# Attention over 1444 positions in eight cores: the score pass that finds row maxima, in four 361-column blocks reduced two at a time instead of three blocks reduced one at a time

**Profile.** The page is one execution under the profiler, slowest core; times in us unless marked ns, Lnnn a source line. Parts: engine busy times, 40 slices in busy tenths (PEclk is TensorE's granted clock), DMA queues, the critical chain, the costliest instruction groups (busy, mean ns, idle before and its releaser), DMA issues. The chain is left out here.

```text
span 667.6 us, 12945 instructions; the slowest of 8 cores (662.5 to 667.6 us)
## 1 busy us (share of the span) xinstructions
PE 601.0 (90%) x4841; PEld 288.5 (43%) x4841; DVE 495.0 (74%) x1529; ACT 388.1 (58%) x580; POOL 24.7 (4%) x53
## 2 busy tenths in 40 slices
PE   6367999999999999999999999999986798499776
PEld 2233344444444444444444444434433344288546
DVE  2869898988989989899898998988710434399441
ACT  4456466666666666666666666666695064188420
POOL 3200000000000000000000000000000023000000
PEclk9758699999999999999999999999999599799967
DMA  6684524325234053251431623300000411221000
GB/s 166 162 194 83 141 46 132 72 79 138 51 92 115 27 137 71 70 124 30 111 77 48 146 65 91 84 4 5 4 5 4 114 34 42 75 78 69 1 0 4
DMA packets 28200, 49.94 MB, mean 75 GB/s; under 512 B 12998, under 2 KB 19594, under 8 KB 26202
## 3 DMA queue, kind: packets, MB, share of 16 engines
q1 hardware_dynamic: 27482, 48.82, 29.4%
q10 hardware_dynamic: 656, 0.29, 0.3%
HBM read 41.78 MB, written 6.07 MB: 72 GB/s over the span
## 5 line engine op out<-in xcount | busy, mean ns | idle before, releaser
L762 DVE CUSTOM_DVE_ANT_0 p_bank<-p_bank,strip 121x484 f32<-121x484 f32 (+2 forms) x576 | 362.3, 690 | 41.8 <-PE p_bank L440 41.8
L645 ACT ACTIVATE work<-p_bank 121x968 f32<-121x968 f32 x192 | 187.7, 978 | 154.9 <-PE p_bank L469 135.0
L440 PE MATMUL p_bank<-keys,queries 72*121 72x484 bf16 (+2 forms) x576 | 171.6, 399 | 10.1 <-DVE tops L762 6.8
L460 PE MATMUL p_bank<-queries,keys 111*121 111x484 bf16 (+2 forms) x576 | 154.5, 376 | 4.1 <-ACT work L645 4.0
L486 PE MATMUL p_bank<-work,values 121*32 121x361 f32 (+1 forms) x1536 | 153.1, 469 | 0.0
L440 PEld LDWEIGHTS p_bank<-keys,queries 72*121 72x121 bf16 (+1 forms) x576 | 65.8, 137 | 145.3 <-DVE tops L762 110.5
L647 ACT ACTIVATE work<-p_bank 121x476 f32<-121x476 f32 x192 | 107.9, 562 | 0.0
L460 PEld LDWEIGHTS p_bank<-queries,keys 111*121 111x121 bf16 (+1 forms) x576 | 68.5, 133 | 77.9 <-ACT work L645 32.9
L762 DVE DVE_READ_ACCUMULATOR2_ANT tops<- 121x1 f32 (+1 forms) x576 | 81.1, 141 | 0.0
L469 PE MATMUL p_bank<-band,turn_in 108*32 108x284 bf16 (+13 forms) x1088 | 59.1, 254 | 0.0
L469 PEld LDWEIGHTS p_bank<-band,turn_in 108*32 108x32 bf16 (+1 forms) x1088 | 21.4, 93 | 50.6 <-issue 50.6
(11 more groups left out here) (240 smaller groups left out, 409.0 us busy)
## 6 DMA issues: line engine op xcount, KB each, us to landing
strip<-in_line SPq DMA_DIRECT2D x16, 1311.6 KB
queries<-d_qp SPq DMA_DIRECT2D x15, 203.1 KB
keys<-d_kp SPq DMA_DIRECT2D x15, 203.1 KB
t_krows<-d_kc SPq DMA_DIRECT2D x14, 203.1 KB
t_cbias<-in_cross_line SPq DMA_DIRECT2D x4, 564.1 KB
d_step<-step_rows SPq DMA_DIRECT2D x12, 135.4 KB
keys<-d_step SPq DMA_DIRECT2D x16, 101.5 KB
w<-in_w SPq DMA_DIRECT2D x6, 256.0 KB, 11.8
```

Of the source, the lines that this page charges most:

```text
L440: nc.tensor.matmul(a_ps[0:rows, n % A_BANKS, 0:w], m.queries[j][0:NPROD, KT * t:KT * t + rows], m.keys[j][0:NPROD, CH * c:CH * c + w], sta ...
L460: far = nc.tensor.matmul(b_ps[0:rows, c, 0:CW[c]], m.keys[j][0:ROWS, KT * t:KT * t + rows], m.queries[j][0:ROWS, CH * c:CH * c + CW[c]], s ...
L645: nc.scalar.activation(out[:, 0:CH * LOW].rearrange("p (c x) -> p c x", c=LOW), b_ps[0:rows, 0:LOW, 0:CH], ACT.Exp).then_inc(low_exp, 1)
L762: nc.vector.tensor_tensor_reduce(out=block_ps, in0=block_ps, in1=m.strip[i][0:rows, x0:x0 + w], scale=1.0, scalar=-3e38, op0=ALU.add, op1= ...
```

**Starting point.**

- median of 3 runs: 671.79 us (669.72 to 674.21)
- the profiled execution: 669.48 us; span of its slowest core 667.6 us
- TensorE busy: 601.0 us, 90% of the span
- VectorE busy: 495.0 us, 74%
- ScalarE busy: 388.1 us, 58%
- from 100 to 132 us, a stretch of the loop over heads: TensorE 31.80 of 32.00 us, VectorE 28.82, ScalarE 20.69, granted clock 1.00
- from 60 to 80 us, first passes ahead of the loop: TensorE 17.92 of 20.00 us, VectorE 17.21, granted clock 0.57
- VectorE's add and maximum, all blocks: 576 operations, 362.3 us, 690 ns each, and 576 reads of the accumulator of 141 ns
- starts of three such operations in one tile: 219.08, 219.66 and 220.28 us
- first-pass matmuls: 576, 171.6 us, 399 ns each

**Task.**

```python
def _rel_bias(emb, qlen, klen):
    rp = jnp.arange(klen)[None, :] - jnp.arange(qlen)[:, None]
    bucket = jnp.where(rp < 0, jnp.minimum(-rp, MD - 1), jnp.minimum(rp, MD - 1) + MD)
    return emb[bucket].transpose(2, 0, 1)

def _mha(xq, xkv, w_in, b_in, w_out, b_out, bias):
    ...
    scores = jnp.einsum('bhqd,bhkd->bhqk', q, k) / jnp.sqrt(jnp.asarray(hd, xq.dtype))
    scores = scores + bias[None]                # 16 heads x 1444 x 1444 on each core
    attn = jax.nn.softmax(scores, axis=-1)      # needs the maximum of each row of scores
    out = jnp.einsum('bhqk,bhkd->bhqd', attn, v)
    ...
```

**Change tried.** The first pass of a tile is four matmuls of 361 columns, each in a bank of its own, where it was three of 484, 484 and 476. VectorE takes two banks with one operation over 2 x 361 elements, so there are two reductions in a tile instead of three, and two partial maxima in place of three. The four banks are now two pairs: a tile's first pair always lies in banks 0 and 1, its second in banks 2 and 3. TensorE waits once per pair, until the pair of two pairs earlier is reduced, and VectorE waits until both matmuls of a pair are done. The counts in the waits and the places of six interleaved steps (`LAST_ATTENTION`) follow the new number of blocks; `A_EACH`, worked out from `NA`, becomes 4.

```diff
--- before.py
+++ after.py
@@ -50,7 +50,10 @@
 DTS = dict(fp32=mybir.dt.float32, bf16=mybir.dt.bfloat16)
 GROUP = 4
 SLOTS = 4
-NA = NT * NC
+FC = 4
+PAIR = 2
+NA = NT * FC
+NM = NA // PAIR
 A_BANKS = 4
 B_BANKS = NC
 LOW = 2
@@ -60,7 +63,7 @@
 O_DMAS = NQ + 1
 CLEN = QC + Q
 
-LAST_ATTENTION = (8, 12, 16, 20, 24, 28)
+LAST_ATTENTION = (10, 16, 21, 26, 32, 37)
 DECODER_TENSOR = (8, 10, 11, 12, 13, 17, 18, 20, 21) + (22,) * 4 + (23,) * 4
 DECODER_SCALAR = (8,) + (14,) * 3 + (15,) * 3 + (16,) * 3 + (17,) * 3 + (18,) * 3 + (19, 19, 22)
 KSLOTS = 5
@@ -204,7 +207,7 @@
         x_in = [sem(f"x_in{c}") for c in range(NC)]
         qk_st, first_in = sem("qk_st"), sem("first_in")
         n1 = Norm(nc, ctx, m, "n1", "d_n1s", "d_n1b")
-        tops = [sb(f"tops{i}", [KT, NT, NC], fp32) for i in range(2)]
+        tops = [sb(f"tops{i}", [KT, NT, PAIR], fp32) for i in range(2)]
         shift, shift_rest = sb("shift", [KT, NT], fp32), sb("shift_rest", [KT, NT], fp32)
         pieces = sb("pieces", [128, 3, 32], bf16)
         turned = [sb(f"turned{i}", [128, 3, 32], bf16) for i in range(2)]
@@ -300,7 +303,7 @@
 
 
             place_shift(0)
-            sp.wait_ge(maxed, NA)
+            sp.wait_ge(maxed, NM)
             load_strip(sp, m, 2)
             for h in range(1, SLOTS):
                 if h > 1:
@@ -320,7 +323,7 @@
                     step_group_stores(sp, m, u + 2)
                 if u + 3 < H:
 
-                    sp.wait_ge(maxed, NA * (u + 2))
+                    sp.wait_ge(maxed, NM * (u + 2))
                     load_strip(sp, m, u + 3)
                 if 2 <= u < 2 + LATE_PIECES:
                     at = early + LATE_WIDTH * (u - 2)
@@ -380,7 +383,7 @@
             def decoder():
 
                 pe.wait_ge(n1.normed, 1)
-                pe.wait_ge(maxed, NA * H)
+                pe.wait_ge(maxed, NM * H)
                 pe.wait_ge(self_in, 64)
                 nc.tensor.matmul(bank[:, 0, 0:Q], m.weight("s_q"), n1.out[:, :], start=True, stop=True).then_inc(sq_mm, 1)
                 nc.tensor.matmul(bank[:, 1, 0:Q], m.weight("s_k"), n1.out[:, :], start=True, stop=True).then_inc(sk_mm, 1)
@@ -429,16 +432,16 @@
             def first_pass(u, n):
 
                 j = u % SLOTS
-                t, c = n // NC, n % NC
-                rows, w = rows_of(t), CW[c]
+                t, c = n // FC, n % FC
+                rows = rows_of(t)
                 if n == 0 and u:
                     pe.wait_ge(m.loaded[j], SCORED_DMAS * 16 * scored_loads(u))
                 elif n == 0:
                     pe.wait_ge(first_in, 16 * 12)
-                if u * NA + n >= A_BANKS:
-                    pe.wait_ge(maxed, u * NA + n + 1 - A_BANKS)
-                nc.tensor.matmul(a_ps[0:rows, n % A_BANKS, 0:w], m.queries[j][0:NPROD, KT * t:KT * t + rows],
-                                 m.keys[j][0:NPROD, CH * c:CH * c + w], start=True, stop=True).then_inc(scored, 1)
+                if u * NA + n >= A_BANKS and n % PAIR == 0:
+                    pe.wait_ge(maxed, (u * NA + n - A_BANKS) // PAIR + 1)
+                nc.tensor.matmul(a_ps[0:rows, n % A_BANKS, 0:QC], m.queries[j][0:NPROD, KT * t:KT * t + rows],
+                                 m.keys[j][0:NPROD, QC * c:QC * c + QC], start=True, stop=True).then_inc(scored, 1)
 
             def exponents(u, t):
 
@@ -751,19 +754,19 @@
             dve.wait_ge(dve_zeroed, 3)
             for u in range(H):
                 i, j = u % 2, u % SLOTS
-                for n in range(NA):
-                    t, c = n // NC, n % NC
-                    rows, w = rows_of(t), CW[c]
+                for n in range(NM):
+                    t, c = n // PAIR, n % PAIR
+                    rows = rows_of(t)
                     if n == 0:
                         dve.wait_ge(m.strip_in[i], 16 * (u // 2) + 16)
-                    x0 = CH * c - KT * t + STRIP0
-                    dve.wait_ge(scored, u * NA + n + 1)
-                    block_ps = a_ps[0:rows, n % A_BANKS, 0:w]
+                    x0 = PAIR * QC * c - KT * t + STRIP0
+                    dve.wait_ge(scored, u * NA + PAIR * n + PAIR)
+                    block_ps = a_ps[0:rows, PAIR * c:PAIR * c + PAIR, 0:QC]
                     nc.vector.tensor_tensor_reduce(
-                        out=block_ps, in0=block_ps, in1=m.strip[i][0:rows, x0:x0 + w], scale=1.0, scalar=-3e38,
+                        out=block_ps, in0=block_ps, in1=m.strip[i][0:rows, x0:x0 + PAIR * QC].rearrange("p (c x) -> p c x", c=PAIR), scale=1.0, scalar=-3e38,
                         op0=ALU.add, op1=ALU.max, accum_out=tops[i][0:rows, t, c:c + 1]).then_inc(maxed, 1)
                 s = u * 6
-                dve.wait_ge(maxed, u * NA + NA)
+                dve.wait_ge(maxed, u * NM + NM)
                 nc.vector.tensor_reduce(shift[:, :], tops[i][:, :, :], AX.X, ALU.max, negate=True).then_inc(shift_step, 1)
                 dve.wait_ge(shift_step, s + 1)
                 nc.vector.tensor_scalar(shift[:, :], shift[:, :], m.left[0:KT, u:u + 1], None, ALU.add).then_inc(shift_step, 1)
```

**Estimate beforehand.** TensorE was taken to bound the loop over heads and VectorE the 17 tiles ahead of it. The sum was 671.8 + 11 - 2 = 681 us, 8 times in 10 between 671 and 691.

**Effect.** New time over old: 1.0255, so slower.

The changed kernel takes 689.94 us (median; 689.04 to 691.28) where the kernel before takes 673.0 us beside it: 1.0255 times as long, 95% interval 1.0217 to 1.0292. It is about 17 us slower.

A forecast was written before the change was run, and what follows sets the result against it.

The forecast's parts named there:

- Cheaper reductions buy nothing in the loop: Loop over heads: TensorE is the bound at 2.28 us a tile and VectorE idles 0.28 us, so cheaper reductions gain nothing.
- 0.92 us for a pair: VectorE's reduction of a pair, 722 columns: about 0.92 us, starting every 0.87 us.
- the fourth matmul and weight load hid: First pass of a tile: matmul columns stay 1444 and the fourth weight load should hide.
- A longer stall at each head's end: After the shift, both pairs wait 0.6 us: 1.2 us lost in place of 0.4, 14 x 0.8 = +11 us.
- how finely the banks come free: Head's end in the loop: the next tile's first matmul must wait for a whole pair to be reduced, stalling 0.6 us.
- Ahead of the loop VectorE is the bound and 2 us are won: Before the loop over heads: VectorE is the bound for 17 tiles; 0.12 us each gives back at most 2 us.
- half a sentence: Ahead of the loop: gain less than 2 us at the granted clock of 0.57, where waiting for two matmuls costs more.

**Why the prediction named the right side and too small a loss.**

The prediction was 681 us, as the sum of 11 us lost in the loop over heads and 2 us won ahead of it; measured were 689.94 us. The time lies between the 671 and 691 us that were given as the range, in part by luck: the loop was put 3 us too dear, the part ahead of it 12 us too cheap.

**The main cause.** The changed first pass has less room between TensorE and VectorE. Four banks held one tile and a third when a tile was three blocks; now that it is four, they hold exactly one tile. The kernel before with only three of its four banks in use, so with room for exactly one tile and nothing else changed, took 687.98 us against 673.07 (1.0224 times; the change 1.0255 times, intervals overlap), with a head of 27.82 us as in the changed kernel. That one run reproduces the loss in the loop to 0.01 us a head. The time from the first first-pass matmul to head 1 came within 1 us too (72.2 against 73.0 us, 63.1 before), but there the room is shown for a part only: the first pass of head 0 took 30.9 us with the three banks, 33.1 us with the change and 25.0 us before, and a longer stretch at the lower clock in head 0 went with the rest. What the change saves on VectorE, 19 us of busy time, was idle time already.

**Cheaper reductions buy nothing in the loop: right.** TensorE set the tile's time of about 2.25 us before and after; eleven of twelve tiles are unchanged. The predicted 0.92 us for a pair was 0.933 us, and the fourth matmul and weight load hid: with four of the seven shift operations left out, the changed kernel ran a head in 27.06 us, less than the 27.26 us before.

**A longer stall at each head's end: the stall right, its size and the reason given for it wrong.** TensorE waits there for banks that VectorE leaves unreduced while it forms the shift. Predicted were 0.8 us more in each of 14 heads, 11 us; measured were 0.61 us more in the 13 heads from 1 to 14 that have such an end, 8 us. The stall was put at 0.6 us for each of the two pairs, 1.2 us in place of 0.4 us; it was 0.46 and 0.50 us. The first pair began at 249.10 us, 1.00 us after VectorE was back, where the prediction counted 1.14 us. The reason that the prediction named was how finely the banks come free. That is not it: with every bank reduced by itself, four operations a tile, a head took 28.00 us, longer than with pairs. What counts is that the last matmul of a tile needs the whole tile before it reduced, where it had needed two thirds of it. That the shift is the other half of the stall was shown by cutting four of its seven operations: the tile at the head's end fell from 3.15 to 2.33 us.

**Ahead of the loop VectorE is the bound and 2 us are won: the step that failed.** The prediction took it that VectorE, the slower engine there, stays the bound, so that each of 17 tiles gains 0.12 us. Instead that stretch, with head 0, grew from 63.1 to 73.0 us. The trace before does show VectorE busy for all 10 us of 49 to 59 us, with the clock at 1.00. But the prediction rested on one average, over 60 to 80 us, which leaves out the first 21 us of the first pass and takes in 6 us of head 0. Inside the first pass, projections of 1.6 to 1.9 us each at the lower clock stand between first-pass matmuls, and VectorE came through them on what lay in the banks. Four reductions begun every 0.62 us last for 2.5 us; two of 0.87 us last for 1.7 us. Behind such a projection VectorE waited 0.26 us before the change, at 47.93 us, and 1.24 to 1.70 us after it. It was then busy for 5.55 us of 49 to 59 us at the lower clock, and for 8.04 us on a core where the clock was up. Two of the projections also stood between the matmuls of a pair: with these moved, the first pass of head 0 took 27.0 us in place of 28.4 on cores whose clock rose equally early.

**The clock more than doubled that, and was left out of the sum but for half a sentence.** In the kernel before, the granted clock rose from 0.50 to 1.00 (1.2 to 2.4 GHz) at 45 to 48 us on all cores, 7 to 9 us after the first first-pass matmul; TensorE was recorded busy for all of the 10 us from that matmul. After the change TensorE was busy for 8.7 of those 10 us on every core, and the clock rose at 50 to 100 us, by core. Two cores with the rise at 50 and 51 us took 67.9 and 67.8 us for the stretch and the one at 100 us took 79.3 us, so some 5 us are lost with an early rise and up to 11.5 us more without one. Two cores of other runs, whose clock was low for no longer than before (24 and 25 us of the stretch), took 66.5 us with four reductions and 67.3 us with filler matmuls added. From these the hand-over alone, the waits of the two engines for each other, is estimated at about 4 us, which leaves about 6 of the 10 us to the clock. As the time is that of the slowest core, an unlucky clock on any core counts. The Trainium skill, TensorE: Matmul & The Clock Gate, section "A second HAM failure mode: psum-queue depth-cycling", says that small idle times between groups of matmuls that cycle through the banks can make the clock go back and forth. Ahead of the loop this case's trace agrees in part: after the change the clock was 0.50 in 49 to 59 us beside waits for VectorE, but before it, it was 1.00 in the same 10 us, with TensorE busy for only 8.29 of them. In the loop it does not, as the granted clock is 0.99 to 1.00 in the stretches of 32 us from 100 to 484 us, with idle times of 0.39 and 0.34 us at each head's end.

**What stays open.** Why cores of one execution get the clock back at such different times was not settled, and neither was whether TensorE's smaller busy time delays it. With four reductions a tile TensorE was busy for 10.0 of the first 10 us on seven cores, as before the change, and the clock still rose 13 to 14 us after the first first-pass matmul. Filler matmuls ahead of each pair were to bring it up by 50 us everywhere; it rose at 45 to 62 us, and the kernel took 691.27 us, no less than without them. Moving two projections so that they no longer split a pair made the first rise even (51 to 54 us on all cores) but the lower clock then lasted longer in head 0, and the kernel took 687.58 us. So the clock's part is read from differences between cores and not from a run that held it fixed. What pairs as such, without split ones and apart from the room, cost ahead of the loop was not measured either.

**What to carry to other kernels.**

Count the room between two engines in work, not in banks: four banks were used before and after, but they held 1936 columns and then 1444, and the last block of a unit had to wait for the whole unit before it. The Trainium skill, Perfetto Trace Analysis, section "Matmuls", has it that "Independent matmul groups should rotate through different PSUM banks so the ACT/DVE evacuation of one overlaps the next group's matmuls"; both kernels do that, and the traces add that it matters how much the rotation holds when one side is away. Here VectorE was away for 1.7 us of shift in each head; with room for a tile and a third the tile at that place took 2.57 us, with room for one tile 3.15 to 3.35 us, and an ordinary tile takes 2.25 us. A quick test is to take one buffer away from the old kernel: it cost 15 us here and showed the loop's loss in one run.

**What had not been expected of the hardware.**

The granted clock in one program, on cores with the same instructions, first rose at any time from 50 to 100 us, and the time of a core went with it (675.9 us for a rise at 51 us, 687.7 us for one at 100 us). TensorE's recorded busy time did not tell the cores apart: it was 8.7 of the first 10 us of the first pass on all eight. The stalls in the loop, at the upper clock, never brought it down.
